# Attention block on one core: the LayerNorm statistics of batches 0 to 6 move behind the last row maximum

## The chip, the cores and the metric

One core of one Trainium2 chip runs the whole program. The metric is device time in microseconds (us), the median of several executions; lower is better.

## What is computed

The reference takes `x` of shape (8, 128, 32, 32), that is 8 batches of 1024 tokens with 128 channels, through three layers:

```python
qkv = (tokens @ w_proj + b_proj).reshape(B, N, 8, 48)
q, k, v = jnp.split(qkv, 3, axis=-1)
attn = jax.nn.softmax(jnp.einsum('bihd,bjhd->bijh', q, k) * 16 ** -0.5, axis=2)
t = einsum('bijh,bjhd->bihd', attn, v).reshape(B, N, 128) @ w_out + b_out + tokens
t = t + spiking_attention(layernorm(t))      # layernorm: mean and variance of each token
t = t + expert_of_each_token(layernorm(t))   # one of 8 experts, chosen by a router
```

The change touches only the mean and the variance of each token for the first `layernorm`, and the place in the program where they are taken.

## The kernel before

**Stages.** First comes the softmax attention (`attention_kernel`), then a middle stage (spiking attention, router) and an expert stage. The attention is a block of its own: the five engines meet at its end before any of them starts the middle stage.

**Tiles and loops of the attention.** There are 16 steps: step s handles batch s // 2 and one group of four heads. A step has 16 blocks, numbered t = 0 to 255 through the program. In a block, TensorE makes four score tiles of 128x512 (two matmuls each, L532), four half row maxima of later scores (L523, `max`) and one weighted sum (`pv`, eight matmul records, L566). ScalarE takes the exponential of the scores (L655). VectorE reduces each half maximum straight from PSUM (L741). The maxima run ahead of the scores by about 28, so the last of them stands at block 242 and blocks 243 to 255 have none.

**PSUM slots.** The maxima and the transposed outputs (`oturn`, L617) share three PSUM banks, called `slot`. TensorE may fill a slot again only when VectorE has read it: a maximum by its reduction, an `oturn` by a reciprocal (L780) and a product (L782).

**The order.** `job_order` writes the order of all work by hand: every job gets a key, ten units to a block, and is sorted by it. Every engine walks this one list and takes the jobs that are its own, strictly in that order. Beside its scores and maxima, each pair of steps (one batch) has side jobs for TensorE: `oturn` at two blocks of each step, `proj`, `v`, `back`, `out`, `mturn`. After an `out` job the output of 512 tokens stands in `t_all`. Before the change, each `out` is followed by two `stats` jobs (L792, `bn_stats` of two 128-token tiles) some two and three blocks later, and two `aggr` jobs (L798, `bn_aggr`) some four and five blocks later. They are VectorE's, so they stand in its queue among the reductions.

**Who uses the statistics.** Within the attention only GpSimd waits for them. After its last other job it waits for the semaphore `s_aggr` to show that batches 0 to 6 are done, and runs `normalise`: one addition (L1892), one power of -0.5 over 56 columns (L1894), and 16 normalised tiles of batches 0 and 1 (L1897). The middle stage reads these after the engines have met. Batch 7's statistics are taken at the very end, by VectorE, in both versions.

Of the kernel before, what the change touches and what calls it, by code (L numbers as in the profile page):

```python
# [8 lines left out]
ALU = mybir.AluOpType  # L9
# [3 lines left out]
B, C, N = 8, 128, 1024  # L13
# [5 lines left out]
KT = N // P  # L19
# [4 lines left out]
LN_EPS = 1e-5  # L24
# [19 lines left out]
STEPS = UNITS = B * G  # L44
# [5 lines left out]
BLOCKS = 2 * KT  # L50
# [9 lines left out]
STATS = 4  # L60
# [22 lines left out]
def side_jobs(s):  # L83

    b, g = s // G, s % G
    jobs = [(10 if g == 0 else 26 - BLOCKS, "oturn", (s, 0))]
    if s:
        jobs.append((2, "oturn", (s - 1, 1)))
    for n in (0, 1):
        q = 2 * s + 1 + n  # L90
        if q < 2 * UNITS:
            jobs.append((5 if q == 1 else 4 + 8 * n, "mturn", (q,)))
    if g == 0:
        if b + 1 < B:
            jobs += [(at, "proj", (b + 1, n)) for n, at in enumerate((0, 1, 3, 5))]
        if b:
            jobs += [(6, "back", (b - 1, 1)), (8, "out", (b - 1, 1))]
        else:
            jobs.append((7, "bias", ()))
    else:  # L100
        if b + 1 < B:
            jobs += [(6, "v", (b + 1, 0)), (8, "v", (b + 1, 1))]
        jobs += [(13, "back", (b, 0)), (15, "out", (b, 0))]
    return jobs


def job_order():

    placed = []

    def put(at, kind, args):
        placed.append((at, len(placed), kind, args))

    m = AHEAD_FIRST
    for t in range(STEPS * BLOCKS):
        maxima = min(2, 2 * UNITS * QB - m)
        put(10 * t, "front", (t // BLOCKS, t % BLOCKS, m, maxima))
        put(10 * t + 1, "rear", (t // BLOCKS, t % BLOCKS, m, maxima))
        put(10 * t + 12, "pv", (t // BLOCKS, t % BLOCKS))
        m += maxima  # L120
        if t % 2 and m < 2 * t + 2 + AHEAD_MAX and maxima:
            put(10 * t + 7, "solo", (m,))
            m += 2
    for s in range(STEPS):
        for at, kind, args in side_jobs(s):
            t = s * BLOCKS + at
            put(10 * t + 10.5 if kind == "oturn" else 10 * t + 4, kind, args)
            if kind == "out":
                b, k = args
                for n in range(2):  # L130
                    put(10 * t + 23 + 10 * n, "stats", (b, 2 * k + n))
                    put(10 * t + 42 + 10 * n, "aggr", (b, 2 * k + n))
    t = 10 * STEPS * BLOCKS + 20
    for n, (kind, args) in enumerate([("oturn", (STEPS - 1, 1)), ("back", (B - 1, 1)), ("out", (B - 1, 1)),
                                      ("stats", (B - 1, 2)), ("stats", (B - 1, 3)), ("aggr", (B - 1, 2)), ("aggr", (B - 1, 3))]):
        put(t + n + 30, kind, args)
    placed.sort(key=lambda j: j[:2])
    first = [("proj", (0, n)) for n in range(4)] + [("v", (0, n)) for n in range(2)]
    first += [("solo", (n,)) for n in range(0, QB + 2, 2)] + [("mturn", (0,))]
    first += [("solo", (n,)) for n in range(QB + 2, AHEAD_FIRST, 2)]  # L140
    return first + [j[2:] for j in placed]
# [31 lines left out]


ORDER = job_order()
USES = [use for job in ORDER for use in begun_by(job)]
S_USE = {use: n for n, use in enumerate(u for u in USES if u[0] in S_KINDS)}
# [38 lines left out]
def attention_kernel(nc, sb, psum, sem, x, w_proj, b_proj, w_out, b_out, t_all, mv, ident, identb, parts_dram,  # L216
# [25 lines left out]
    stats = sb("stats_a", [P, KT, 6], F32)  # L242
# [36 lines left out]
    s_aggr = sem("s_aggr")  # L279
# [5 lines left out]
    def wait_filled(eng, use):  # L285

        by, count = FILL[use]
        eng.wait_ge((s_fill if use[0] in S_KINDS else m_fill)[by], count)
# [45 lines left out]
    with nc.Block() as block:  # L334
# [88 lines left out]
        @block.gpsimd  # L423
        def _(pool):
            pool.memset(ident[:, :], 0.0).then_inc(s_made, 1)
            pool.memset(identb[:, :], 0.0).then_inc(s_made, 1)
            pool.wait_ge(s_made, 2)
            for m in (ident, identb):
                pool.affine_select(out=m[:, :], in_=m[:, :], compare_op=ALU.not_equal, fill=1.0, base=0,
                                   pattern=[[-1, P]], channel_multiplier=1).then_inc(s_const, 1)  # L430

            def ones_rows(i):
                for base in TILE_ROW:
                    pool.memset(stack_k[i][base + 32:base + 64, A, :, :], 1.0).then_inc(s_ones, 1)

            def max_parts(q):
                i = q % 2
                pool.wait_ge(s_least, q + 1)
                if q >= 2:
                    wait_filled(pool, ("mturn", (q - 2,)))  # L440
                pool.tensor_copy(m_parts[i][:, 0, :], neg_max[i][:, :]).then_inc(s_mcast, 1)  # L441
                pool.wait_ge(s_mcast, q + 1)
                pool.tensor_tensor(m_parts[i][:, 1, :], neg_max[i][:, :], m_parts[i][:, 0, :],
                                   ALU.subtract).then_inc(s_mp, 1)

            def split(b, n):

                src, part = block_parts(n)
                done = 3 * (4 * (b - 1) + n)
                if n == 0:  # L450
                    if b == 1:
                        for i, count in enumerate(PUT_DMAS):
                            pool.wait_ge(s_put[i], 16 * count)
                    else:
                        pool.wait_ge(s_parts, (b - 1) * (16 * PARTS_DMAS))
                wait_taken(pool, ("proj", (b, n)))
                pool.tensor_copy(part[0], src[:, :]).then_inc(s_chain, 1)  # L457
                pool.wait_ge(s_chain, done + 1)
                pool.wait_ge(s_split, b * 4 + n)
                pool.tensor_tensor(rest[:, :], src[:, :], part[0], ALU.subtract).then_inc(s_chain, 1)  # L460
                pool.wait_ge(s_chain, done + 2)
                pool.tensor_copy(part[1], rest[:, :]).then_inc(s_chain, 1)
                pool.wait_ge(s_chain, done + 3)
                pool.tensor_tensor(part[2], rest[:, :], part[1], ALU.subtract).then_inc(s_split, 1)

            pool.wait_ge(s_const, 2)
            ones_rows(0)
            pool.wait_ge(s_ones, 2)
            pool.wait_ge(s_split, 4)
            for i in range(2):  # L470
                pool.memset(v_sb[i][:, :, :, DH:32], 1.0).then_inc(s_const, 1)
            pool.wait_ge(s_const, N_CONST)
            for i in range(1, STACK_BUFS):
                ones_rows(i)
                pool.wait_ge(s_ones, 2 * i + 2)
            max_parts(0)
            for b in range(B):
                if b + 1 < B:
                    split(b + 1, 0)
                max_parts(4 * b + 1)  # L480
                if b + 1 < B:
                    for n in range(1, 4):
                        split(b + 1, n)
                max_parts(4 * b + 2)
                pool.wait_ge(s_xr, 16 * (b + 1))
                if b == 0:
                    wait_taken(pool, ("bias", ()))
                pool.tensor_scalar(xr[:, :], xr[:, :], b_sum[:, 0:1], None, ALU.add).then_inc(s_xb, 1)  # L488
                max_parts(4 * b + 3)
                if b + 1 < B:  # L490
                    max_parts(4 * b + 4)

            pool.wait_ge(s_aggr, STATS * (B - 1))
            wait_filled(pool, ("v", (B - 1, 1)))
            normalise(pool)

        @block.tensor
        def _(pe):
# [1360 lines left out]
def build(nc, x, w_proj, b_proj, w_out, b_out, wq, wk, wv, wr, br, w1, b1, w2, b2, out):  # L1859
# [9 lines left out]
    with ExitStack() as top:  # L1869
# [4 lines left out]
        mv_a = sb("mv_a", [P, TILES, 2], F32)  # L1874
        w_raw = sb("w_raw", [P, 3, C], F32)
        var1 = sb("var1", [P, TILES], F32)
        rstd1 = sb("rstd1", [P, TILES], F32)
        power = sb("power", [P, TILES], F32)
# [3 lines left out]
        s_first = sem("first")  # L1882
# [2 lines left out]
            for n, w in enumerate((wq, wk, wv)):  # L1885
                sp.dma_start(w_raw[:, n, :], w).then_inc(s_raw, 16)

        def normalise(pool):

            cols = slice(0, (B - 1) * KT)  # L1890
            pool.memset(power[:, :], -0.5).then_inc(s_first, 1)
            pool.tensor_scalar(var1[:, cols], mv_a[:, cols, 1], LN_EPS, None, ALU.add).then_inc(s_first, 1)  # L1892
            pool.wait_ge(s_first, 2)
            pool.tensor_tensor(rstd1[:, cols], var1[:, cols], power[:, cols], ALU.pow).then_inc(s_first, 1)  # L1894
            pool.wait_ge(s_first, 3)
            for t in range(2 * KT):
                pool.tensor_scalar(z[t // KT][:, t % KT, :], t_all[:, t, :], mv_a[:, t:t + 1, 0], rstd1[:, t:t + 1],  # L1897
                                   ALU.subtract, ALU.mult).then_inc(s_first, 1)

        with ExitStack() as ctx:  # L1900
            attention_kernel(nc, *allocators(ctx), x, w_proj, b_proj, w_out, b_out, t_all, mv_a, ident, identb,
# [102 lines left out]
```

## Time and profile before

| | us |
|---|---|
| median of 3 runs | 1119.66 (1119.33 to 1120.30) |
| span of the profiled execution | 1115.8 |
| median less this span | 3.9 |
| VectorE busy | 872.3 (78%) |
| TensorE busy | 1062.0 (95%) |
| GpSimd busy | 327.7 (29%) |

The span runs from the first to the last instruction of one profiled execution; 3.9 us of the median lie outside it. A busy share counts the time in which an engine has at least one instruction under way.

### The profile page before, as it was taken

What the parts mean: (1) busy time and instruction counts of PE and PEld (TensorE: products, weight loads), DVE (VectorE), ACT (ScalarE), POOL (GpSimd) and SP (SyncE); (2) the same over time, 40 slices, a digit from 0 to 9 for tenths busy, and PEclk for the clock granted to TensorE, in tenths of its full rate; (3) what the DMA queues carried; (4) which work ended last, traced back from release to release, by engine and by line L of the source; (5) the groups of instructions that cost most, each with busy time, mean ns of one, the idle gap of its engine ahead of it and who ended that gap; (6) DMA issues with size and microseconds to landing.
All of it is one profiled execution on the core that took longest, in us unless ns stands there. A gap on an engine that the chain in (4) does not pass through costs nothing. (4 is left out here: it accounts for less than half of the span.)

```text
span 1115.8 us, 23586 instructions
## 1 busy us (share of the span) xinstructions
PE 1062.0 (95%) x7976; PEld 492.5 (44%) x7984; DVE 872.3 (78%) x1961; ACT 782.3 (70%) x1677; POOL 327.7 (29%) x384
## 2 busy tenths in 40 slices
PE   5999999999999999999999999999989997989996
PEld 2122333333233333323333332332256666889996
DVE  4989988988988988898799889897047876564474
ACT  2168777877787787788788778878857743646664
POOL 4041031104104011310510221003532666575453
PEclk8599999999999999999999999999999997999998
DMA  4507104402700530360071043000060112233364
GB/s 105 113 11 176 23 2 115 96 9 58 152 2 1 147 63 1 80 131 2 5 177 30 1 109 82 2 2 21 1 169 28 34 35 62 66 80 93 93 207 144
DMA packets 58636, 76.09 MB, mean 68 GB/s; under 512 B 15465, under 2 KB 33897, under 8 KB 58521
## 3 DMA queue, kind: packets, MB, share of 16 engines
q1 hardware_dynamic: 53944, 65.50, 24.8%
q0 software_dynamic: 4320, 8.89, 2.4%
q8 instruction: 68, 1.11, 0.4%
q14 instruction: 48, 0.39, 0.1%
q10 hardware_dynamic: 256, 0.20, 0.1%
HBM read 47.64 MB, written 26.65 MB: 67 GB/s over the span
## 5 line engine op out<-in xcount | busy, mean ns | idle before, releaser
L741 DVE TENSOR_REDUCE neg_half<-slot 128x1 f32<-128x512 f32 x1024 | 636.0, 681 | 85.4 <-PE slot L523 82.4
L655 ACT ACTIVATE probs<-ring 128x512 f32<-128x512 f32 x1024 | 534.3, 602 | 101.3 <-PE ring L532 100.8
L532 PE MATMUL ring<-stack_q,stack_k 50*128 50x512 bf16 (+1 forms) x2048 | 417.6, 382 | 0.7 <-issue 0.7
L523 PE MATMUL slot<-stack_k,stack_q 48*128 48x512 bf16 x1024 | 366.6, 392 | 15.1 <-DMA stack_q<-parts_dram 9.3
L566 PE MATMUL acc<-probs,v_sb 128*32 128x512 f32 x2048 | 273.4, 606 | 0.0
L532 PEld LDWEIGHTS ring<-stack_q,stack_k 50*128 50x128 bf16 (+1 forms) x2048 | 131.1, 94 | 234.6 <-issue 171.2
L523 PEld LDWEIGHTS slot<-stack_k,stack_q 48*128 48x128 bf16 x1024 | 95.9, 94 | 166.5 <-DVE neg_half L741 111.7
L1703 ACT ACTIVATE mask<-bank,w_of 128x128 f32<-128x128 f32 x284 | 81.1, 369 | 51.5 <-PE bank L1669 50.6
L441 POOL CAST m_parts<-neg_max 128x16 bf16<-128x16 f32 x32 | 6.3, 198 | 351.6 <-DVE neg_max L747 351.6
L1642 POOL DMA_INDIRECT rows_tok<-mask,x_in x71 | 72.0, 1013 | 59.9 <-DVE mask L1737 54.7
L1669 PE MATMUL bank<-xt,w_of 128*128 128x128 f32 x568 | 78.0, 281 | 6.2 <-DVE w_of L1727 4.4
L1678 PE MATMUL bank<-w_sb,mask 128*128 x568 | 76.2, 278 | 0.4 <-ACT mask L1703 0.4
L1669 PEld LDWEIGHTS bank<-xt,w_of 128*128 128x128 f32 x568 | 70.7, 196 | 8.4 <-DVE w_of L1727 7.4
L1056 POOL DMA_INDIRECT rows_in<-z_all,pos x64 | 63.1, 986 | 37.1 <-PE bank L1154 11.4
L1678 PEld LDWEIGHTS bank<-w_sb,mask 128*128 128x128 f32 x568 | 69.7, 193 | 1.2 <-issue 0.9
L566 PEld LDWEIGHTS acc<-probs,v_sb 128*32 128x32 f32 x2048 | 40.4, 107 | 61.1 <-issue 35.4
L457 POOL CAST parts<-full 128x512 bf16<-128x512 f32 x28 | 17.1, 611 | 144.2 <-ACT full L700 144.2
L488 POOL TENSOR_SCALAR xr<-xr,b_sum 128x1024 f32<-128x1024 f32 x8 | 22.8, 2845 | 109.7 <-DMA xr<-in_x 109.7
L1737 DVE TENSOR_TENSOR mask<-bank,b_sb 128x128 f32<-128x128 f32 x71 | 20.6, 291 | 38.0 <-PE bank L1678 38.0
L1271 ACT ACTIVATE mask<-bank 128x512 bf16<-128x512 f32 (+1 forms) x80 | 35.6, 470 | 17.1 <-PE bank L1166 15.0
L1727 DVE COPY w_of<-w_sb 128x516 f32 x71 | 31.9, 449 | 17.3 <-issue 13.9
L601 PE MATMUL ring<-xp,w_qk 128*128 128x512 f32 x64 | 38.8, 701 | 0.8 <-DMA xp<-in_x 0.8
(178 smaller groups left out, 1005.3 us busy)
## 6 DMA issues: line engine op xcount, KB each, us to landing
parts_dram<-parts SPq DMA_DIRECT2D x30, 384.0 KB, 5.0
stack_k<-parts_dram SPq DMA_DIRECT2D x32, 192.0 KB, 4.0
stack_q<-parts_dram SPq DMA_DIRECT2D x64, 96.0 KB, 3.8
x_in<-rows_in SPq DMA_DIRECT2D x71, 64.5 KB, 2.1
xp<-in_x SPq DMA_DIRECT2D x8, 512.0 KB, 5.2
stack_k<-parts_dram SPq DMA_DIRECT2D x32, 128.0 KB, 3.5
xr<-in_x SPq DMA_DIRECT2D x8, 512.0 KB, 3.8
out<-zt SPq DMA_DIRECT2D x16, 256.0 KB, 3.4
```

Of the source, the lines that this page charges most:

```text
L523: return pe.matmul(out[:, :], queries(u, BB, q % 2, ht)[rows, qt * P:(qt + 1) * P], stack_k[u % STACK_BUFS][rows, BB, ht, half * HALF:(hal ...
L532: return pe.matmul(out[:, :], stack_k[s % STACK_BUFS][rows, run, ht, kt * P:(kt + 1) * P], queries(s, run, half, ht)[rows, :], start=run = ...
L566: mm = pe.matmul(acc[32 * h:32 * h + 32, :], v_sb[s // G % 2][:, kt, s % G * HG + h, :], probs[:, j % PROBS, h, :], start=(kt == 0), stop= ...
L601: pe.matmul(out[:, :], w_qk[s][:, :], xp[b % 2][:, half * HALF:(half + 1) * HALF], start=True, stop=True).then_inc(s_fill[0], 1)
L655: act.activation(probs[:, j % PROBS, h, :], ring[n % S_BANKS][:, :], ACT.Exp).then_inc(s_empty[n % S_BANKS], 1)
L741: dve.tensor_reduce(neg_half[q % 2][:, half, k:k + 1], slot[n % M_BANKS][:, :], AX.X, ALU.max, negate=True).then_inc(m_empty[n % M_BANKS], 1)
L1056: pool.indirect_dma_start(rows_in, bass.IndirectOffsetOnAxis(ap=pos[:, t:t + 1], axis=0), z_all[:, t, :], None).then_inc(s_sent[sum(b >= n ...
L1271: act.activation(mask[b % 2][:, m, lo:hi], bank_of(job)[:, 0:hi - lo], ACT.Sign).then_inc(s_taken["act"], 1)
L1642: pool.indirect_dma_start(rows_tok, bass.IndirectOffsetOnAxis(ap=x_in[:, s % X_RING, C:C + 1].bitcast(U32), axis=0), y[:, s % Y_RING, :], ...
L1669: mm = pe.matmul(ps_h[s % 2][:, k * P:(k + 1) * P], w1_of[:, s % 2, k * P:(k + 1) * P], xt[:, s % 2, :], start=True, stop=True)
L1678: mm = pe.matmul(ps_y[s % 2][:, 0:C], hid_t[:, s % 2, k * P:(k + 1) * P], w2_flat[:, bass.ds(start + k * C, C)], start=(k == 0), stop=(k = ...
L1703: last = act.activation(hid_t[:, s % 2, k * P:(k + 1) * P], ps_h[s % 2][:, k * P:(k + 1) * P], ACT.Gelu, bias=w1_of[:, s % 2, HID + k:HID ...
```

## The change

`job_order` no longer puts `stats` and `aggr` behind each `out`. It notes the first block without a maximum (`behind`, 243 here) and puts the four `stats` and four `aggr` jobs of batch b, for b = 0 to 6, at block 243 + b. Batch 7's first half is listed by hand, in the place in the order that it had before. `normalise` takes its inverse roots in two pieces: 16 columns once two batches are done, then the 16 normalised tiles, then 40 columns once seven batches are done.

```diff
     m = AHEAD_FIRST
+    behind = STEPS * BLOCKS - B
     for t in range(STEPS * BLOCKS):
         maxima = min(2, 2 * UNITS * QB - m)
+        if not maxima:
+            behind = min(behind, t)
...
-            if kind == "out":
-                b, k = args
-                for n in range(2):
-                    put(10 * t + 23 + 10 * n, "stats", (b, 2 * k + n))
-                    put(10 * t + 42 + 10 * n, "aggr", (b, 2 * k + n))
+    for b in range(B - 1):
+        for kind in ("stats", "aggr"):
+            for k in range(STATS):
+                put(10 * (behind + b) + 3, kind, (b, k))
...
-    for n, (kind, args) in enumerate([("oturn", (STEPS - 1, 1)), ("back", (B - 1, 1)), ("out", (B - 1, 1)),
+    for n, (kind, args) in enumerate([("stats", (B - 1, 0)), ("stats", (B - 1, 1)), ("aggr", (B - 1, 0)),
+                                      ("aggr", (B - 1, 1)), ("oturn", (STEPS - 1, 1)), ("back", (B - 1, 1)),
...
-            pool.wait_ge(s_aggr, STATS * (B - 1))
             wait_filled(pool, ("v", (B - 1, 1)))
-            normalise(pool)
+            normalise(pool, lambda batches: pool.wait_ge(s_aggr, STATS * batches))
...
+            def inverse_roots(first, last, done):
+                cols = slice(first * KT, last * KT)
+                wait_statistics(last)
+                pool.tensor_scalar(var1[:, cols], mv_a[:, cols, 1], LN_EPS, None, ALU.add).then_inc(s_first, 1)
+                pool.wait_ge(s_first, done + 1)
+                pool.tensor_tensor(rstd1[:, cols], var1[:, cols], power[:, cols], ALU.pow).then_inc(s_first, 1)
+                pool.wait_ge(s_first, done + 2)
+
             pool.memset(power[:, :], -0.5).then_inc(s_first, 1)
-            pool.tensor_scalar(var1[:, cols], mv_a[:, cols, 1], LN_EPS, None, ALU.add).then_inc(s_first, 1)
-            pool.wait_ge(s_first, 2)
-            pool.tensor_tensor(rstd1[:, cols], var1[:, cols], power[:, cols], ALU.pow).then_inc(s_first, 1)
-            pool.wait_ge(s_first, 3)
+            inverse_roots(0, 2, 1)
             for t in range(2 * KT):
...
+            inverse_roots(2, B - 1, 3 + 2 * KT)
```

## Rows read from the trace of the kernel before

**Rows 1.** Busy time in step 14: us, then PE, PEld, DVE, ACT, POOL, granted clock, DMA.

```profile
727.90:770.66 42.76, 42.33 (x328) 13.21 (x328) 40.19 (x81) 33.99 (x67) 3.68 (x5) 1.00 0.04 14
```

**Rows 2.** Waits of the whole span: total us, times, longest.

```profile
PEld slot L523 <- DVE neg_half L741: 111.7, 280, 1.1
```

**Rows 3.** TensorE's timeline, steps 2 and 14: starts of `pv`; start, duration, instructions.

```profile
183.38 1.07 PE L566 MATMUL acc<-probs,v_sb 128*32 128x512 f32 x8
...
187.07 1.07 PE L566 MATMUL acc<-probs,v_sb 128*32 128x512 f32 x8
...
728.18 1.06 PE L566 MATMUL acc<-probs,v_sb 128*32 128x512 f32 x8
...
731.98 1.07 PE L566 MATMUL acc<-probs,v_sb 128*32 128x512 f32 x8
...
751.61 1.06 PE L566 MATMUL acc<-probs,v_sb 128*32 128x512 f32 x8
...
755.31 1.06 PE L566 MATMUL acc<-probs,v_sb 128*32 128x512 f32 x8
...
758.12 1.07 PE L566 MATMUL acc<-probs,v_sb 128*32 128x512 f32 x8
```

**Rows 4.** VectorE's timeline in step 14, around an `oturn`.

```profile
753.26 0.48 DVE L792 BATCH_NORM_STATS2 stats_a<-t_all 128x6 f32<-128x128 f32 x2
753.67 1.27 DVE L741 TENSOR_REDUCE neg_half<-slot 128x1 f32<-128x512 f32 x2
...
756.67 0.48 DVE L792 BATCH_NORM_STATS2 stats_a<-t_all 128x6 f32<-128x128 f32 x2
757.07 2.46 DVE L741 TENSOR_REDUCE neg_half<-slot 128x1 f32<-128x512 f32 x4
```

**Rows 5.** A weight load of TensorE for a maximum in step 14, with its wait.

```profile
757.79 0.09 PEld L523 LDWEIGHTS slot<-stack_k,stack_q 48*128 48x128 bf16 x1 [0.72 <-DVE neg_half L741]
```

**Rows 6.** TensorE's timeline in steps 5 and 9, which hold no statistics.

```profile
300.18 1.07 PE L566 MATMUL acc<-probs,v_sb 128*32 128x512 f32 x8
...
303.59 1.06 PE L566 MATMUL acc<-probs,v_sb 128*32 128x512 f32 x8
...
514.37 1.07 PE L566 MATMUL acc<-probs,v_sb 128*32 128x512 f32 x8
...
517.68 1.06 PE L566 MATMUL acc<-probs,v_sb 128*32 128x512 f32 x8
...
520.18 1.06 PE L566 MATMUL acc<-probs,v_sb 128*32 128x512 f32 x8
```

**Rows 7.** VectorE's timeline in step 7, ahead of an `oturn`.

```profile
397.48 1.29 DVE L741 TENSOR_REDUCE neg_half<-slot 128x1 f32<-128x512 f32 x2 [0.30 <-issue]
```

**Rows 8.** VectorE's timeline behind the last maximum, in step 15.

```profile
775.75 0.42 DVE L782 TENSOR_TENSOR o_t<-slot,inv 128x256 f32<-128x256 f32 x1
793.69 0.26 DVE L780 RECIPROCAL inv<-slot 128x16 f32<-128x16 f32 x1 [17.52 <-PE slot L617]
793.98 0.42 DVE L782 TENSOR_TENSOR o_t<-slot,inv 128x256 f32<-128x256 f32 x1
```

**Rows 9.** VectorE's timeline in the middle stage: statistics of eight tiles in a row.

```profile
835.60 1.64 DVE L1390 BATCH_NORM_STATS2 stats<-t_all 128x6 f32<-128x128 f32 x8
837.28 0.64 DVE L1397 BATCH_NORM_AGGREGATE mv<-stats 128x2 f32<-128x6 f32 x8
```

**Rows 10.** TensorE's timeline in step 15: the job that reads the product of 793.98.

```profile
799.48 0.66 PE L624 MATMUL ring<-ident,o_t 128*128 128x128 f32 x4
```

**Rows 11.** GpSimd's timeline, end of the attention and start of the middle stage.

```profile
775.97 9.32 POOL L1894 TENSOR_TENSOR rstd<-var,power 128x56 f32<-128x56 f32 x1
785.41 12.46 POOL L1897 TENSOR_SCALAR xp<-t_all,mv_a,rstd 128x128 f32<-128x128 f32 x16
814.42 0.20 POOL L1028 MEMSET causal<- 128x128 bf16 x1 [16.55 <-POOLq L334]
...
815.52 1.67 POOL L1066 TENSOR_TENSOR rstd<-var,power 128x8 f32<-128x8 f32 x1
```

More of the change, by code:

```diff
@@ L127, in job_order @@
             put(10 * t + 10.5 if kind == "oturn" else 10 * t + 4, kind, args)
-            if kind == "out":
-                b, k = args
-                for n in range(2):
-                    put(10 * t + 23 + 10 * n, "stats", (b, 2 * k + n))
-                    put(10 * t + 42 + 10 * n, "aggr", (b, 2 * k + n))
+    for b in range(B - 1):
+        for kind in ("stats", "aggr"):
+            for k in range(STATS):
+                put(10 * (behind + b) + 3, kind, (b, k))
     t = 10 * STEPS * BLOCKS + 20
-    for n, (kind, args) in enumerate([("oturn", (STEPS - 1, 1)), ("back", (B - 1, 1)), ("out", (B - 1, 1)),
-                                      ("stats", (B - 1, 2)), ("stats", (B - 1, 3)), ("aggr", (B - 1, 2)), ("aggr", (B - 1, 3))]):
+    for n, (kind, args) in enumerate([("stats", (B - 1, 0)), ("stats", (B - 1, 1)), ("aggr", (B - 1, 0)),
+                                      ("aggr", (B - 1, 1)), ("oturn", (STEPS - 1, 1)), ("back", (B - 1, 1)),
+                                      ("out", (B - 1, 1)), ("stats", (B - 1, 2)), ("stats", (B - 1, 3)),
+                                      ("aggr", (B - 1, 2)), ("aggr", (B - 1, 3))]):
         put(t + n + 30, kind, args)
@@ L1886, in load_raw, with normalise @@
                 sp.dma_start(w_raw[:, n, :], w).then_inc(s_raw, 16)
-        def normalise(pool):
-            cols = slice(0, (B - 1) * KT)
+        def normalise(pool, wait_statistics):
+            def inverse_roots(first, last, done):
[5 more added lines that the diff above has]
+                pool.wait_ge(s_first, done + 2)
             pool.memset(power[:, :], -0.5).then_inc(s_first, 1)
-            pool.tensor_scalar(var1[:, cols], mv_a[:, cols, 1], LN_EPS, None, ALU.add).then_inc(s_first, 1)
-            pool.wait_ge(s_first, 2)
-            pool.tensor_tensor(rstd1[:, cols], var1[:, cols], power[:, cols], ALU.pow).then_inc(s_first, 1)
-            pool.wait_ge(s_first, 3)
+            inverse_roots(0, 2, 1)
             for t in range(2 * KT):
```

## Prediction, made before the changed kernel was run

> **What bounds the kernel now.** I read the busy times of one step first [rows 1]. TensorE has something under way in 42.33 of 42.76 us at full granted clock, VectorE in 40.19. That alone would make TensorE the bound and VectorE's jobs free. The Trainium skill, "Trainium Kernel Development and Optimization", section Performance Expectations, warns against this reading: matmuls are pipelined, so their busy time is a bad measure of how close a kernel is to its limit.
>
> The waits say more [rows 2]: TensorE's weight loads for a maximum waited 280 times, 111.7 us together, for a reduction to free a slot. In a block without side jobs VectorE reduces four half maxima in 2.46 us [rows 4], and such a block lasts 2.50 us (517.68 to 520.18, rows 6). So VectorE is nearly full there; it catches up only where TensorE has a side job. An `oturn` is a bad place for more VectorE work: it takes one of the three slots and VectorE's reciprocal and product besides.
>
> Then I took the starts of consecutive `pv` groups as block lengths, in steps with statistics [rows 3] and without [rows 6]. This is the comparison that prices the change, since it shows what reaches TensorE. The statistics of a batch make two clusters in an even step. In the second, two `bn_stats` of 0.48 us stand right ahead of the reductions that an `oturn`'s block waits for, two more in the next block [rows 4], and there TensorE's load waits 0.72 us for a reduction [rows 5].
>
> **Removed from the loop.** Second cluster, block with `oturn`: 3.69 us in step 2 (183.38 to 187.07), 3.70 in step 14 (751.61 to 755.31) [rows 3]; without statistics 3.31 (514.37 to 517.68) [rows 6]. Gain 0.38 to 0.39. Block after it: 758.12 less 755.31 is 2.81 [rows 3] against 2.50 [rows 6]. Gain 0.31. First cluster, block with `oturn`: 731.98 less 728.18 is 3.80 [rows 3] against 303.59 less 300.18, 3.41 [rows 6]. Gain 0.39. Both `bn_aggr` pairs and the first pair of `bn_stats` I cost at nothing: TensorE's `proj` or VectorE's lead covers them, and the blocks they stand in are as long as those without. If that cover were gone they would have cost more before, and the gain would be larger, not smaller.
>
> Together 0.38 + 0.31 + 0.39 = 1.08 us a batch. The even steps 2 to 14, seven of them, carry the clusters, one for each of batches 0 to 6; steps 2 and 14 are the first and the last. 7 x 1.08 is 7.6 us. Nothing else of the loop's work changes: no matmul, no transfer and no wait of SyncE leaves or moves, so all queues but VectorE's and GpSimd's keep their order.
>
> The bounds. Below, one block in the odd steps stays long without statistics: in step 7 the reductions began 0.30 us late with no releaser shown [rows 7]. If such stalls of the instruction stream took the first cluster's gain everywhere, 7 x 0.69 = 4.8 us would be left. Above, if the first cluster came down to the shorter 3.31, the gain would be 7 x (0.38 + 0.31 + 0.49) = 8.3 us. I take 7.6, since both lengths compared belong to the same kind of block.
>
> **Added behind the last maximum.** VectorE now runs 56 `bn_stats` and 56 `bn_aggr` in one piece after the `oturn` product at 775.75 (all times here on the old clock; the whole end moves forward by the gain). Eight tiles cost 837.28 + 0.64 - 835.60 = 2.32 us in a row [rows 9], seven batches 16.2 us: 776.2 to 792.4. VectorE was idle for 17.52 us there [rows 8], until the next `oturn` at 793.69. So the end fits with 1.3 us to spare. If each pair of `bn_stats` cost its 0.48 us as in the loop [rows 4], a batch would take 4 x 0.48 + 0.64 = 2.56 us, and the end would be at 794.1. Queued behind the statistics are that reciprocal and product (0.7 us together); no maximum waits for their slot any more, and what reads them is TensorE's transpose at 799.48 [rows 10], 5.1 us after the product's end at 794.40 [rows 8]. A late end of a few us is hidden too. Cost taken: nothing; at most 1 us if the statistics took half as long again (24.3 us, to 800.5, product to 801.2, 1.7 us late less what ScalarE's own lag absorbs).
>
> **GpSimd's end.** Its wait for the statistics now ends after two batches: 776.2 + 2 x 2.32 = 780.8. The power costs 1.67 us for 8 columns and 9.32 for 56 [rows 11], that is 0.16 a column and 0.4 fixed: 2.9 us for 16, 6.8 for 40. With 12.46 us for the 16 tiles [rows 11] and about 1 us for two short additions and waits, GpSimd ends near 780.8 + 2.9 + 12.5 + 6.8 + 1 = 804.0; the statistics of batch 6, at 792.4, are long there when the second piece asks for them. Before it ended at 797.9; the engines meet at about 814.4 [rows 11]. So GpSimd has 10.4 us left and I cost its longer path at nothing. Queued behind it on GpSimd is only the middle stage's start. Batch 7's statistics keep their place, so VectorE's last work, after which the engines meet, is as before.
>
> A place where GpSimd could lose is the overlap of its work with VectorE's statistics, which this trace never shows: in it GpSimd's tiles ran while VectorE was idle. The nearest bound is full blocking: GpSimd's 23.2 us begin only at 792.4 and end at 815.6, 1.2 us late. The Trainium skill, "SBUF — State Buffer", section Who interferes with whom, has GpSimd and VectorE share a port pair as an exclusive lock, but only for VectorE instructions with two SBUF inputs or in its two-port modes. No row here tests that for `bn_stats`, which has one input; by that rule the cost is nothing, by the worst reading of the lock it is these 1.2 us.
>
> **The sum.** 1115.8 us of span less 7.6 gives 1108.2; with the 3.9 us outside the span 1112.1 us, 0.68% below the median of 1119.66, whose runs spread by 1 us.
>
> **Rivals.**
> - *Part of the gain.* A cluster's delay is only passed on: VectorE, freed of 0.5 us, meets another limit of the `oturn` block, as in step 7. For it: rows 7; against it: only that one of the odd steps shows it. Gain 4.8, 1114.9 us. Chance 0.10.
> - *Hidden anyway.* TensorE, busy 99% [rows 1], is the bound, and the blocks that lasted longer do so for another reason than the statistics. Against it: the two kinds of `oturn` block differ in nothing else that VectorE or TensorE does, and the wait named is for VectorE [rows 5]. 1119.7 us. Chance 0.03.
> - *The end grows.* The statistics hold the product beyond 799.5, or GpSimd, locked out, ends 1.2 to 2 us late. Gain 7.6 less up to 2: 1114.1. Chance 0.05.
> - *Slower: GpSimd ends the attention.* Each power, however few its columns, costs the 9.32 us of the long one, GpSimd is locked out until 792.4, and the tiles run at half their speed: 792.4 + 9.3 + 24.9 + 9.3 + 1 is 836.9, 22.5 us after 814.4, net 14.9 slower, 1134.6. It decides for slower from an end of GpSimd beyond 822 (10.4 of room is gone, then the 7.6). Against it: 8 columns cost 1.67 us [rows 11]. Chance 0.02.
> - *The forecast.* 1112.1, by itself 1111.2 to 1113. Chance 0.80.
>
> **How the numbers follow.** A measurement of this kernel can tell about 0.2% (2.2 us) from no change. The forecast, the partial gain and the grown end are all faster by more: 0.95, less a little for an end that takes most of the gain: 0.94. Hidden gives the 0.04 of no difference, the GpSimd end the 0.02 of slower. The range takes the upper bound of the gain with half a us of spread in the runs (1119.66 - 8.3 - 0.5 = 1110.9) and reaches up past the grown end to the partial gain, 1115.0.
>
> **What the profile of the changed kernel would show.** Right: the `oturn` blocks of even steps at 3.3 to 3.4 us and the block behind at 2.50; the last `oturn` product but two (775.75 now) some 7.6 us earlier; one run of 56 `bn_stats` and `bn_aggr` of about 16 us behind the `oturn` product, and the reciprocal after it with little or no idle time ahead; GpSimd idle for about 10 us before the middle stage; the stretch from that product to the middle stage as long as now (775.75 to 814.42 is 38.7 us) [rows 8, 11]. Wrong: even steps' `oturn` blocks still at 3.7 to 3.8 with another releaser, a wait of TensorE's transpose L624 for the product, or GpSimd's second power as the last work before the engines meet.

## The result, and the profile after

The changed kernel took 1110.32 us (median of 4, 1107.65 to 1111.88) against 1119.49 us (median of 4, 1116.32 to 1120.30) for the kernel before beside it: ratio 0.9918, 95% interval 0.9896 to 0.9939, that is 6.8 to 11.6 us less. The forecast of 1112.1 has the right sign and its gain of 7.6 us lies inside that interval, but the time lies below the range, which began at 1110.9. The span of the profiled execution fell by 5.7 us, from 1115.8 to 1110.1.

TensorE's timeline after, step 14: the starts of `pv`, to be read beside [rows 3].

```profile
719.65 1.06 PE L569 MATMUL acc<-probs,v_sb 128*32 128x512 f32 x8
722.15 1.06 PE L569 MATMUL acc<-probs,v_sb 128*32 128x512 f32 x8
725.56 1.06 PE L569 MATMUL acc<-probs,v_sb 128*32 128x512 f32 x8
...
745.20 1.07 PE L569 MATMUL acc<-probs,v_sb 128*32 128x512 f32 x8
748.51 1.07 PE L569 MATMUL acc<-probs,v_sb 128*32 128x512 f32 x8
751.01 1.06 PE L569 MATMUL acc<-probs,v_sb 128*32 128x512 f32 x8
```

The block with the first `oturn` lasts 725.56 less 722.15, 3.41 us, where it lasted 3.80; the second 3.31 instead of 3.70, the block behind it 2.50 instead of 2.81. These are the lengths that steps without statistics had before [rows 6].

The first block of step 14 fell too, to 722.15 less 719.65, 2.50 us. It had taken 728.18 less 725.44, 2.74 us, before, with a pair of `bn_stats` in it; a line of TensorE's timeline before and one of VectorE's:

```profile
725.44 1.06 PE L566 MATMUL acc<-probs,v_sb 128*32 128x512 f32 x8
```

```profile
726.74 0.47 DVE L792 BATCH_NORM_STATS2 stats_a<-t_all 128x6 f32<-128x128 f32 x2
```

One block of an odd step shrank as well, the `oturn`'s block of step 7 in which [rows 7] stand, from 3.83 to 3.41 us; its `pv` starts before, then after:

```profile
395.45 1.07 PE L566 MATMUL acc<-probs,v_sb 128*32 128x512 f32 x8
399.28 1.07 PE L566 MATMUL acc<-probs,v_sb 128*32 128x512 f32 x8
```

```profile
393.45 1.06 PE L569 MATMUL acc<-probs,v_sb 128*32 128x512 f32 x8
396.86 1.06 PE L569 MATMUL acc<-probs,v_sb 128*32 128x512 f32 x8
```

VectorE's timeline after, the same place as [rows 4], and TensorE's weight load that answers to [rows 5]:

```profile
746.85 1.29 DVE L744 TENSOR_REDUCE neg_half<-slot 128x1 f32<-128x512 f32 x2
748.05 0.25 DVE L783 RECIPROCAL inv<-slot 128x16 f32<-128x16 f32 x1
748.34 0.42 DVE L785 TENSOR_TENSOR o_t<-slot,inv 128x256 f32<-128x256 f32 x1
748.68 4.49 DVE L744 TENSOR_REDUCE neg_half<-slot 128x1 f32<-128x512 f32 x7
```

```profile
750.69 0.09 PEld L526 LDWEIGHTS slot<-stack_k,stack_q 48*128 48x128 bf16 x1 [0.42 <-DVE neg_half L744]
```

Nothing stands between the reductions but the `oturn`'s own reciprocal and product, and the load waits 0.42 us instead of 0.72, the same as in a block without side jobs.

VectorE's timeline after, behind the last maximum, beside [rows 8]: first and last batch of the seven.

```profile
768.64 0.42 DVE L785 TENSOR_TENSOR o_t<-slot,inv 128x256 f32<-128x256 f32 x1
768.99 1.63 DVE L795 BATCH_NORM_STATS2 stats_a<-t_all 128x6 f32<-128x128 f32 x8
770.54 0.62 DVE L801 BATCH_NORM_AGGREGATE mv_a<-stats_a 128x2 f32<-128x6 f32 x8
...
782.94 0.63 DVE L801 BATCH_NORM_AGGREGATE mv_a<-stats_a 128x2 f32<-128x6 f32 x8
786.58 0.26 DVE L783 RECIPROCAL inv<-slot 128x16 f32<-128x16 f32 x1 [3.01 <-PE slot L620]
```

The seven batches take 768.99 to 783.57, 14.6 us, and VectorE still waits 3.01 us for the next `oturn`. GpSimd's timeline after, beside [rows 11]:

```profile
773.67 2.94 POOL L1898 TENSOR_TENSOR rstd<-var,power 128x16 f32<-128x16 f32 x1
776.72 12.43 POOL L1904 TENSOR_SCALAR xp<-t_all,mv_a,rstd 128x128 f32<-128x128 f32 x16
789.12 0.31 POOL L1896 TENSOR_SCALAR var<-mv_a 128x40 f32<-128x40 f32 x1
789.52 6.79 POOL L1898 TENSOR_TENSOR rstd<-var,power 128x40 f32<-128x40 f32 x1
807.32 0.20 POOL L1031 MEMSET causal<- 128x128 bf16 x1 [11.00 <-POOLq L338]
```

GpSimd ends at 796.31 and is idle for 11.00 us until the engines meet. More than half of its 16 tiles, the first 6.9 us of 12.43, ran beside VectorE's statistics, and the 16 took as long as alone [rows 11].

### The profile page after: what moved, and what is told of

Same layout as the page of the kernel before. It is cut to its first block and busy times, and to the rows that moved or that the text cites. A ratio compares the mean times of both kernels' runs of the same rounds, so it can differ in the third digit from the quotient of the medians.

```text
span 1110.1 us, 23588 instructions
## 1 busy us (share of the span) xinstructions
PE 1058.3 (95%) x7976; PEld 492.5 (44%) x7984; DVE 874.6 (79%) x1961; ACT 780.2 (70%) x1677; POOL 328.3 (30%) x386
## 5 line engine op out<-in xcount | busy, mean ns | idle before, releaser
L535 PE MATMUL ring<-stack_q,stack_k 50*128 50x512 bf16 (+1 forms) x2048 | 412.8, 382 | 0.9 <-issue 0.9
```

What stands on the lines that cost most here:

```text
L535: return pe.matmul(out[:, :], stack_k[s % STACK_BUFS][rows, run, ht, kt * P:(kt + 1) * P], queries(s, run, half, ht)[rows, :], start=run = ...
```

## The experiments

Where a difference of the loop is given below, the loop is the stretch from the first `pv` of step 1 to the last `pv`; block lengths are differences of `pv` starts, as above. Single executions of one kernel differ by up to 9 us, so the loop tells more than the medians.

**1. The changed kernel again**, no edit.

> The changed kernel once more, unchanged. Theory 1 (the gain is what the seven even steps lose, and what was measured beyond it is spread between executions): 7.5 to 8.5 us faster than before over five rounds, and the loop from the first weighted sum to the last 6.5 to 8.5 us shorter than before's. Rival (something outside the loop gained as well): 9 us or more faster, and a stretch outside the loop shorter by 1 us or more in this profile too.

Measured: 1109.52 us (6 runs) against 1118.99 us (17 runs of the kernel before, shared by this and the next three experiments); ratio 0.9930, interval 0.9912 to 0.9948, 5.8 to 9.8 us less. The loop takes 690.58 us, 8.2 less than in the next experiment. The medians differ by 9.5 us, more than theory 1 allows, but the interval holds its 7.5 to 8.5 too. The rival's stretch outside the loop, shorter by 1 us, is not there: against the profile of the next experiment the start is 0.6 us shorter and the stretch behind the attention 2.6 us longer (table of experiment 9).

**2. The kernel before again**, no edit.

> The kernel before once more, unchanged, for the spread. Theory 1: no difference from itself within 1 us in the medians, single executions up to 4 us apart; its loop again 750 us long within 1.5 us, with blocks of 3.7 to 3.8 us at the transposed output in the even steps 2 to 14, and the difference between executions in the stretches before the first weighted sum and behind the attention. Rival: the loop itself varies by 2 us or more.

Measured: 1118.29 us (12 runs, 1114.33 to 1121.49), ratio 1.000, interval 0.9986 to 1.0014. The loop takes 698.75 us, in the first profile it took 698.74: the rival, a loop that varies, is out. (The 750 us of the expectation count from the first `pv` of step 0: 750.3 us here, 750.2 in the first profile.) Single executions spread by 7 us, more than expected.

**3. Only the second cluster moved.**

```diff
...
+            if kind == "out" and args[1] == 0 and args[0] + 1 < B:
+                for n in range(2):
+                    put(10 * t + 23 + 10 * n, "stats", (args[0], n))
+                    put(10 * t + 42 + 10 * n, "aggr", (args[0], n))
...
-            for k in range(STATS):
+            for k in range(2, STATS):
...
```

The counts that VectorE and GpSimd wait for follow the new order.

> Only the second cluster (half of each batch) moves behind the last maximum; the first stays among the blocks. Theory 1: the loop gains 7 x 0.69 = 4.8 us and keeps the 3.8 us blocks at the first transposed output of the even steps; 4.8 to 5.2 us faster than before. Rival (what counts is VectorE's total of work among the blocks): half of the whole gain, 3.8 to 4.6 us, spread over more blocks than these two.

Measured: 1112.59 us, ratio 0.9946 (0.9926 to 0.9966), 3.8 to 8.3 us less. The loop takes 693.42 us, 5.3 less than before. In step 14 the first `oturn`'s block keeps its 3.80 us, the second falls to 3.32:

```profile
718.02 1.07 PE L579 MATMUL acc<-probs,v_sb 128*32 128x512 f32 x8
720.79 1.06 PE L579 MATMUL acc<-probs,v_sb 128*32 128x512 f32 x8
724.59 1.06 PE L579 MATMUL acc<-probs,v_sb 128*32 128x512 f32 x8
...
744.23 1.06 PE L579 MATMUL acc<-probs,v_sb 128*32 128x512 f32 x8
747.55 1.06 PE L579 MATMUL acc<-probs,v_sb 128*32 128x512 f32 x8
750.05 1.06 PE L579 MATMUL acc<-probs,v_sb 128*32 128x512 f32 x8
```

The second cluster is worth its own blocks, and the first cluster's keep theirs. The 0.5 us above 4.8 are 0.4 in step 7, where the stall of [rows 7] is gone, and some 0.02 a batch in a block behind the second cluster, where its `bn_aggr` stood. The block ahead of the first `oturn` still takes 720.79 less 718.02, 2.77 us; with all statistics moved it takes 2.50.

**4. The inverse roots in one piece**, behind all seven batches.

```diff
-            inverse_roots(0, 2, 1)
+            inverse_roots(0, B - 1, 1)
...
-            inverse_roots(2, B - 1, 3 + 2 * KT)
```

> As the changed kernel, but GpSimd takes its inverse roots in one piece of 56 columns once all seven batches are done. GpSimd then begins at about 783.5 on the changed kernel's clock and ends after 0.4 + 9.3 + 12.5 us and two waits near 806, the engines meet at 807.3. Theory 1: no difference from the changed kernel within 0.5 us. Rival (the two pieces carry part of the gain): 1 us or more slower than the changed kernel, with GpSimd the last engine before the middle stage.

Measured: 1110.16 us, ratio to before 0.9925 (0.9905 to 0.9945), no difference from the changed kernel that these runs can tell. The engines meet 1.3 us later behind the last `pv` than in the changed kernel, but GpSimd is not what they wait for. GpSimd's timeline of this kernel:

```profile
790.74 12.43 POOL L1904 TENSOR_SCALAR xp<-t_all,mv_a,rstd 128x128 f32<-128x128 f32 x16
805.83 0.20 POOL L1031 MEMSET causal<- 128x128 bf16 x1 [2.67 <-POOLq L338]
```

It ends at 803.17 and waits 2.67 us. TensorE's last `out` job is what grew: busy time and granted clock (the last figure but two, the share of TensorE's full clock that it was granted) of that stretch, in this kernel, in the changed one, and in the fourth profile of the kernel before (experiment 9):

```profile
800.82:803.72 2.90, 2.90 (x12) 2.50 (x12) 0.00 (x0) 0.00 (x0) 2.34 (x4) 0.51 0.00 0
```

```profile
803.64:805.20 1.56, 1.56 (x12) 1.33 (x12) 0.00 (x0) 0.00 (x0) 0.00 (x0) 1.00 0.00 0
```

```profile
808.49:811.39 2.90, 2.90 (x12) 2.49 (x12) 0.00 (x0) 0.00 (x0) 0.00 (x0) 0.50 0.00 0
```

The same twelve matmuls ran at half the granted clock, 1.2 instead of 2.4 GHz, and an execution of the kernel before shows the same 2.90 us, so it does not come with this edit. The two pieces gave GpSimd room, and no part of the gain shows in them.

**5. Twice the work in the old places.** The kernel before, each `bn_stats` of the attention issued twice, the first time into a spare tile that nobody reads.

```diff
...
+                        dve.bn_stats(stats_too[:, t, :], t_all[:, b * KT + t, :])
                         last = dve.bn_stats(stats[:, t, :], t_all[:, b * KT + t, :])
```

> The kernel before, with each of the attention's first bn_stats issued twice (the first into a spare tile that nobody reads). Theory 1 (a pair of bn_stats ahead of the reductions that an output turn's block or the block behind it waits for goes straight onto TensorE): each such pair adds 0.4 us, three a batch, 7 x 1.2 = 8.4 us in the loop, 0.4 more in step 14 where its first pair has no projection beside it, and up to 1 us in the end, where batch 7's last statistics are the last work: 8.5 to 10 us slower than before. Rival (the slots and side jobs absorb a part): under 6 us slower.

Measured: 1125.63 us against 1118.41 us (14 runs, shared by the four experiments 5 to 8), ratio 1.0073, interval 1.0050 to 1.0095. The medians differ by 7.2 us, less than the 8.5 to 10 expected, but the interval, 5.6 to 10.6, holds both. The loop takes 707.05 us, 8.3 more than before, and the engines meet 0.8 us later behind it. The `oturn` blocks of the even steps grew from 3.80 to 4.18 and from 3.70 to 4.09 us, the block behind from 2.80 to 3.19. VectorE's timeline of this kernel in step 14, and the `pv` starts:

```profile
757.92 0.29 DVE L793 BATCH_NORM_STATS2 stats_too<-t_all 128x6 f32<-128x128 f32 x1
...
758.51 0.27 DVE L794 BATCH_NORM_STATS2 stats_a<-t_all 128x6 f32<-128x128 f32 x1
758.71 1.27 DVE L742 TENSOR_REDUCE neg_half<-slot 128x1 f32<-128x512 f32 x2
```

```profile
756.26 1.06 PE L567 MATMUL acc<-probs,v_sb 128*32 128x512 f32 x8
760.35 1.06 PE L567 MATMUL acc<-probs,v_sb 128*32 128x512 f32 x8
763.54 1.06 PE L567 MATMUL acc<-probs,v_sb 128*32 128x512 f32 x8
```

The reductions start 0.79 us behind the first `bn_stats`, where it was 0.41 with two of them [rows 4], and TensorE's block grows by 0.39. What VectorE spends there reaches TensorE one to one. The first block of step 14 grew as well, from 2.75 to 3.17 us. The three blocks and this one make 8.6 us; the loop grew by 8.3, as the stall of step 7 is missing here too (3.48 us for that block, 3.83 before).

**6. The same work in other places.** The statistics of batches 0 to 5 stay among the blocks, each pair just ahead of a side job of TensorE.

```diff
...
+        t = 10 * BLOCKS * (2 * b + 2)
+        for k, (at, then) in enumerate(((13, 53), (33, 63), (223, 293), (243, 313))):
+            put(t + at, "stats", (b, k))
+            put(t + then, "aggr", (b, k))
...
```

Batch 6, which has no projection beside it, goes behind the last maximum as in the changed kernel.

> As the changed kernel, but the statistics of batches 0 to 5 stay among the blocks, each pair right ahead of a side job of TensorE (projection, v, back, out) during which VectorE was idle; only batch 6's go behind the last maximum. Theory 1 (the place cost the time, not the work): the loop is as long as the changed kernel's within 0.6 us, 7.6 to 8.2 us faster than before. Rival (VectorE's total of work counts, the blocks being nearly full): 2 us or more of the gain is lost, 6 us or less faster than before.

Measured: 1110.00 us, ratio to before 0.9936 (0.9914 to 0.9959). The loop takes 690.35 us, as long as the changed kernel's (690.41 to 690.58). VectorE's timeline of this kernel in an odd step:

```profile
684.12 0.47 DVE L807 BATCH_NORM_STATS2 stats_a<-t_all 128x6 f32<-128x128 f32 x2
685.30 4.98 DVE L756 TENSOR_REDUCE neg_half<-slot 128x1 f32<-128x512 f32 x8 [0.71 <-PE slot L538]
```

Behind the pair VectorE still waits 0.71 us for the next maximum: TensorE was at its `v` job. Six of the seven batches stay among the blocks here, and the loop is no longer for it. The place cost the time, not the work, and the rival (VectorE's total) is out.

**7. and 8. The output turns elsewhere.** A plain block takes 2.50 us, and the expectation puts the turn itself at 0.58. What is left above these 3.08 us in an `oturn`'s block might be saved by moving the turn away from the combined maximum (VectorE's L750, which joins half maxima into whole ones), or behind side jobs.

```diff
-    jobs = [(10 if g == 0 else 26 - BLOCKS, "oturn", (s, 0))]
+    jobs = [(9, "oturn", (s, 0))]
...
-        jobs.append((2, "oturn", (s - 1, 1)))
+        jobs.append((1, "oturn", (s - 1, 1)))
```

> The changed kernel with both output turns of every step one block earlier (at 1 and 9 instead of 2 and 10), so that they no longer fall in the block in which the combined maximum of a half is taken. What is left over the 3.08 us of such a block (2.50 and 0.58 for the turn) is 0.33 at the first turn and 0.24 at the second. Theory 1 (VectorE's small jobs in that block add up on TensorE): a turn's block falls to 3.1 to 3.2 us, 30 of them, 3 to 6 us faster than the changed kernel. Rival (a turn's slot and product cost this wherever it stands): within 1 us of the changed kernel.

```diff
+    jobs = [(8 if g == 0 else 10, "oturn", (s, 0))]
...
+        jobs.append((1 if g == 0 else 6, "oturn", (s - 1, 1)))
```

> The changed kernel with the output turns put right behind side jobs of TensorE that leave VectorE idle: the first of an even step behind its second projection, the second behind its out, the first of an odd step behind its first v; the second of an odd step stays. Theory 1: three of the four turns of a batch lose their 0.24 to 0.33 us, 0.9 us a batch, 5 to 7 us faster than the changed kernel, the fastest of all. Rival: VectorE's work after the slack is late instead, within 1.5 us of the changed kernel.

Measured: 1113.46 us, ratio 0.9953 (0.9932 to 0.9974), and 1110.46 us, ratio 0.9929 (0.9908 to 0.9949). The loops take 691.62 and 691.59 us, 1.1 more than the changed kernel's. Theory 1 failed here. TensorE's timeline of the first of the two, step 14:

```profile
740.88 1.07 PE L569 MATMUL acc<-probs,v_sb 128*32 128x512 f32 x8
742.63 0.66 PE L620 MATMUL slot<-ident,o_sb 128*128 128x128 f32 x4
743.98 1.06 PE L569 MATMUL acc<-probs,v_sb 128*32 128x512 f32 x8
746.72 1.06 PE L569 MATMUL acc<-probs,v_sb 128*32 128x512 f32 x8
```

VectorE's and the weight loads' timelines of the same place:

```profile
743.52 0.25 DVE L783 RECIPROCAL inv<-slot 128x16 f32<-128x16 f32 x1
743.80 0.42 DVE L785 TENSOR_TENSOR o_t<-slot,inv 128x256 f32<-128x256 f32 x1
```

```profile
746.40 0.09 PEld L526 LDWEIGHTS slot<-stack_k,stack_q 48*128 48x128 bf16 x1 [0.66 <-DVE neg_half L744]
```

The turn's block falls to 3.10 us, but the next one, now with the combined maximum in it, rises to 2.74: 5.84 us together, where the changed kernel has 2.50 + 3.31 = 5.81. The reciprocal and product of the turn end at 744.22, in the next block, and a load there waits 0.66 us for a reduction instead of 0.42: what the turn's block saves is paid in the next one. No tried version beats the changed kernel by more than these runs can tell.

**9. Four more profiles**, two of each kernel, no edit.

> The kernel before, unchanged, one more profile to see in which stretch executions differ. Theory 1: from step 1 to the last weighted sum 698.7 us within 0.3; the differences lie ahead of step 1 (104 to 109 us) and behind the attention (301 to 306 us), where the granted clock differs. Rival (the changed kernel pays behind the attention): behind the attention always 301 to 302 us.

> The changed kernel, unchanged, one more profile. Theory 1: 690.5 us within 0.3 from step 1 to the last weighted sum, and behind the attention lengths that overlap with those of the kernel before. Rival (the changed kernel pays behind the attention): 302.5 to 304 us there each time, 1.5 us or more above the kernel before.

> The kernel before, unchanged, once more: as for the profile of it that stands ahead of this one.

> The changed kernel, unchanged, once more: as for the profile of it that stands ahead of this one.

Measured: 1119.57, 1111.71, 1119.17 and 1110.19 us, one execution each. With the two earlier profiles of each kernel (us; each row adds up to the span within 0.1):

| profile | start to step 1 | loop | to the engines' meeting | behind it |
|---|---|---|---|---|
| before, first | 107.20 | 698.74 | 8.52 | 301.34 |
| before, again | 104.89 | 698.75 | 8.53 | 301.13 |
| before, third | 104.15 | 698.80 | 9.59 | 305.26 |
| before, fourth | 104.76 | 698.92 | 9.86 | 303.86 |
| after, first | 108.41 | 690.42 | 8.53 | 302.74 |
| after, again | 104.30 | 690.58 | 8.53 | 303.69 |
| after, third | 107.08 | 690.41 | 8.53 | 303.98 |
| after, fourth | 105.25 | 690.45 | 8.53 | 304.17 |

The loop is 698.80 us before and 690.47 after on the mean, 8.3 us less, with no more than 0.2 us between profiles of one kernel. All else varies by 1 to 4 us and overlaps; the rival, that the changed kernel pays behind the attention, is not borne out, since the third and fourth profiles of the kernel before have 305.26 and 303.86 us there. Behind the attention the granted clock goes with the length: the four profiles with 0.93 or 0.94 over that whole stretch (the first two of each kernel) have 301.13 to 303.69 us, the four with 0.92 have 303.86 to 305.26. The first 20 us behind the meeting in the first and the third profile of the kernel before (the last figure but two is the granted clock):

```profile
814.46:834.46 20.00, 19.15 (x126) 13.38 (x128) 10.52 (x18) 11.79 (x29) 8.59 (x22) 0.91 0.78 212
```

```profile
812.54:832.54 20.00, 19.42 (x91) 12.41 (x92) 9.34 (x17) 10.93 (x27) 8.57 (x22) 0.77 0.78 212
```

At the lower clock TensorE did 91 matmuls in the time of 126.

## Why the prediction was wrong, point by point

- **What bounds the loop: right.** The comparison of blocks with and without statistics held to 0.02 us a block, and experiments 5 and 6 show both of its sides: VectorE's work ahead of those reductions reaches TensorE whole, the same work beside a side job does not reach it. The Trainium skill's warning about matmul busy time ("Trainium Kernel Development and Optimization", Performance Expectations) agrees: TensorE was under way nearly all the time in [rows 1], and the blocks still shrank by 0.3 to 0.4 us.
- **The clusters: right.** Forecast 7.6 us; on the mean of four profiles of each kernel the three blocks, over seven steps, give 2.73 + 2.68 + 2.10 = 7.5 us.
- **"Both `bn_aggr` pairs and the first pair of `bn_stats` I cost at nothing": failed.** The cover was missing in step 14. There is no batch left to project, the first pair stands in a plain block, and that block took 2.74 to 2.78 us in the four profiles before instead of 2.50: 0.26 us. That "the blocks they stand in are as long as those without" does not hold for it. The block with the second cluster's last `bn_aggr` was 0.02 us longer in every even step, 0.16 us together. The prediction even said that missing cover would make the gain larger, but did not look for a step that lacks it.
- **The stall of [rows 7]: misjudged.** It was read as a bound below, something that might take gain away. It went with the change: step 7's first `oturn` block lasted 3.78 to 3.85 us in the four profiles before and 3.41 to 3.48 after, 0.40 us. It was gone in experiments 3 and 6 too, where work stayed among the blocks, and in experiment 5, with more work than before, so it does not hang on VectorE's total. Why it stood there is not shown.
- **The sum.** 7.5 + 0.26 + 0.16 + 0.40 = 8.3 us, the whole difference of the loop. The forecast of 7.6 was 0.7 short. Its upper bound, 8.3, was just reached, and that is chance: it stood for a first cluster that comes down to 3.31 us, and that block stayed at 3.41.
- **"the median of 1119.66, whose runs spread by 1 us": failed, and this is the larger part of the miss.** The 3.9 us cancel: 1115.8 - 7.6 + 3.9 is 1119.66 - 7.6, so the forecast hangs on that median alone. Of the 1.8 us between 1112.1 and 1110.3, 0.7 are the gain; the other 1.1 lie between medians of few runs, and no stretch of the profiles shows them. The later medians of the kernel before, of 17, 14 and 12 runs, are 1118.99, 1118.41 and 1118.29 us, 0.7 to 1.4 under 1119.66, and these runs reach from 1114.33 to 1122.97. So the three runs shown were close to each other by chance, and half a us for the spread was too little: the range began 8.3 + 0.5 under a median that lay about 1 us too high. From the mean of the three later medians, 1118.6, a gain of 8.3 leads to 1110.3, the measured time; that it meets it so closely is luck, as two medians of the changed kernel, 1110.32 and 1109.52, differ by 0.8. "3.9 us outside the span" is wrong by itself too: in every other execution whose span is on record the time is 1.7 to 1.8 us above it (1111.88 to 1110.1). With 1.8 the profiled execution before would have taken about 1117.6 us, 2 us under the median that it was set against.
- **The end: right, with room to spare.** Statistics 14.6 us against 16.2 forecast, 2.1 us a batch in one piece instead of 2.32. GpSimd idle for 11.00 us against 10.4. TensorE's transpose did not wait for the product, which ended at 787.29, 5.1 us ahead of it, and in all four profiles after it is 8.53 us from the last `pv` to the meeting, as in the first two before.
- **The lock between GpSimd and VectorE: not met.** The 16 tiles took 12.43 us, the first 6.9 of them beside the statistics, and 12.46 alone [rows 11]; VectorE took 2.09 and 2.06 us for the two batches in which GpSimd idled and 2.07 for one beside these tiles. The Trainium skill ("SBUF — State Buffer", Who interferes with whom) has only VectorE instructions with two SBUF inputs or in two-port modes contend with GpSimd; by that rule there is no cost here, and the trace agrees for `bn_stats` and `bn_aggr`.
- **The rivals.** Part of the gain: out, both clusters came back whole. Hidden anyway: out. The end grows: not seen. GpSimd ends the attention: not even in experiment 4, with the long root behind all statistics.

What stays open is how much, if anything, the change does outside the loop. Those stretches differ by 1 to 4 us between executions of one kernel, more than eight profiles can average out. The medians of the changed kernel and of experiments 4 and 6, whose loops are as long, lie 8.4 to 9.5 us under those of the kernel before, all over 8.3, though every interval holds 8.3. What decides which execution meets the lower clock was not tried.

## What to carry to other kernels

Price a job that stands in a queue by the blocks in which it stands, each against the same kind of block without it, and look for the one step at the end in which the usual cover is missing. Small work of a nearly full engine is free beside a long job of its consumer and costs its full length ahead of what the consumer waits for next. Before giving a range, take the median from which the gain is subtracted, and its spread, from more than three runs.

## What the hardware showed that was not expected

The loop of 700 us, at a granted clock of 1.00 throughout, repeats within 0.2 us from one execution to the next. The stretch behind the attention differs by up to 4 us, and there the clock goes with it: 301.13 to 303.69 us at 0.93 or 0.94, 303.86 to 305.26 at 0.92. The start differs by 4 us too, but not by the clock: 107.20 us at 0.81, 104.76 at 0.80. In experiment 4 the clock fell to half behind three pauses of TensorE of 0.72 to 0.90 us, and so it did in an execution of the kernel before; in the changed kernel's first profile it stayed full behind the same pauses. A power on GpSimd costs by its columns (16, 40 and 56 columns: 2.94, 6.79 and 9.32 us), so two pieces cost 0.4 us more than one.
